# Contraction rows of the attention scores ordered by head parity, and packed q and k loaded by 12 transfers instead of 18

### What does this kernel compute?

```python
qkv = xw @ w_qkv + b_qkv                        # xw: [128 windows, 64, 96], after group norm
q, k, v = heads(qkv)                            # 12 heads of 8 channels
attn = softmax(einsum('wntd,wnsd->wnts', q, k) * SCALE)
out = einsum('wnts,wnsd->wntd', attn, v) @ w_proj + b_proj
x = x + out
x = x + linear_attention(layer_norm(x))         # not touched
x = x + mixture_of_4_experts(layer_norm(x))     # not touched
```

### What does the change do?

The list of the six products is reordered, and the rows of the contraction are laid out as parity, product, channel instead of product, parity, channel. A load now covers two products of one parity: 16 rows of q or of k, of which 8 come from one part and 8 from another (or from the same part, read twice). Each block has 12 such loads of 96 KB; before it had 6 of 96 KB for q and 12 of 48 KB for k.

```diff
-PRODUCTS = ((0, 0), (0, 1), (0, 2), (1, 0), (1, 1), (2, 0))
+PRODUCTS = ((0, 0), (0, 2), (1, 0), (2, 0), (0, 1), (1, 1))
...
-                for slot, (q_part, k_part) in enumerate(PRODUCTS):
-                    at = slot * 2 * HD
-                    load(q_packed[u][at:at + 2 * HD, :, :].rearrange("p h n -> p (h n)"), q_src[q_part], packed_loaded[u])
+                def two_parts(src, first, second, odd):
+
+                    heads = slice(odd * HD, (odd + 1) * HD)
+                    if first == second:
+                        return src[first, heads, :].unsqueeze(0).broadcast_to([2, HD, HP * N])
+                    return src[first:second + 1:second - first, heads, :]
+
+                for pair in range(SLOTS // 2):
+                    (qa, ka), (qb, kb) = PRODUCTS[2 * pair:2 * pair + 2]
                     for odd in range(2):
-                        own = slice(at + odd * HD, at + (odd + 1) * HD)
+                        at = odd * SLOTS * HD + pair * 2 * HD
+                        own = slice(at, at + 2 * HD)
+                        load(q_packed[u][own, :, :].rearrange("p h n -> p (h n)"), two_parts(q_src, qa, qb, odd),
+                             packed_loaded[u])
                         load(k_split[u][own, odd, :, :, :].rearrange("p h w s -> p (h w s)"),
-                             k_src[k_part, odd * HD:(odd + 1) * HD, :], packed_loaded[u])
+                             two_parts(k_src, ka, kb, odd), packed_loaded[u])
...
-                    pe.wait_ge(packed_loaded[u], 16 * 3 * SLOTS * (k + 1))
+                    pe.wait_ge(packed_loaded[u], 16 * 2 * SLOTS * (k + 1))
```

### What does the profiler show before the change?

The page is one execution under the profiler, slowest core; times in us unless marked ns, Lnnn a source line. Parts: engine busy times, 40 slices in busy tenths (PEclk is TensorE's granted clock), DMA queues, the critical chain, the costliest instruction groups (busy, mean ns, idle before and its releaser), DMA issues.

```text
span 711.6 us, 19877 instructions
## 1 busy us (share of the span) xinstructions
PE 636.1 (89%) x6885; PEld 482.7 (68%) x6885; DVE 535.4 (75%) x1368; ACT 472.6 (66%) x843; POOL 92.9 (13%) x144
## 2 busy tenths in 40 slices
PE   3468898999999999999989789999999999999995
PEld 1246676767776677767668677677777777777774
DVE  6674579478977778887766666788778788878875
ACT  1345666566777667777663546877777777777773
POOL 5000121022102222102210211000000000011000
PEclk9997799699999999999995759999999999999999
DMA  4545455336544455454460003122222222222210
GB/s 106 102 99 106 82 108 108 82 61 117 102 100 101 98 88 110 100 101 95 75 107 2 1 12 82 45 59 62 58 57 56 55 55 55 55 55 55 69 41 22
DMA packets 48652, 52.40 MB, mean 74 GB/s; under 512 B 33961, under 2 KB 44011, under 8 KB 47084
## 3 DMA queue, kind: packets, MB, share of 16 engines
q1 hardware_dynamic: 48620, 51.98, 34.7%
HBM read 39.24 MB, written 12.71 MB: 73 GB/s over the span
## 4 chain that ended last, share of the span: by engine, by line
PE 68%; DVE 16%; DMA 5%; issue 4%; SPq 2%; POOL 2%; ACT 2%; DVEq 0%; ACTq 0%; POOLq 0%
PE ps L775 12%; PE ps L777 12%; PE ps L776 12%; DMA k_split<-parts_dram 4%; DVE neg_max L1173 4%; PE ps L647 3%; PE ps L668 3%; PE ps L730 3%; SPq L391 2%; PE ps L700 2%; PE ps L624 2%; PE ps L620 2%; PE ps L740 2%; PE ps L769 2%; PE ps L634 1%
## 5 line engine op out<-in xcount | busy, mean ns | idle before, releaser
L1476 DVE TENSOR_TENSOR hidden_part<-hidden,hidden_part 128x512 fp32r<-128x512 f32 x192 | 139.7, 746 | 53.2 <-ACT hidden_part L1094 40.9
L1093 ACT ACTIVATE hidden<-ps 128x512 f32<-128x512 f32 x192 | 115.1, 600 | 63.2 <-PE ps L777 63.2
L1094 ACT ACTIVATE hidden_part<-ps 128x512 fp32r<-128x512 f32 x192 | 113.9, 593 | 0.0
L975 ACT ACTIVATE probs<-ps 128x768 f32<-128x768 f32 x64 | 51.9, 811 | 54.5 <-PE ps L668 54.5
L775 PE MATMUL ps<-in_part,up_part 97*128 97x512 f32 x192 | 79.0, 411 | 0.0
L775 PE MATMUL ps<-hidden_part,down_part 128*96 128x512 f32 x192 | 76.7, 400 | 1.7 <-DVE hidden_part L1476 1.7
L776 PE MATMUL ps<-in_part,up_part 97*128 97x512 f32 x192 | 76.9, 400 | 0.0
L777 PE MATMUL ps<-in_part,up_part 97*128 97x512 f32 x192 | 76.4, 398 | 0.0
L777 PE MATMUL ps<-hidden_part,down_part 128*96 128x512 f32 x192 | 75.9, 395 | 0.0
L776 PE MATMUL ps<-hidden_part,down_part 128*96 128x512 f32 x192 | 75.4, 392 | 0.0
L1173 DVE TENSOR_REDUCE neg_max<-ps 128x12 f32<-128x768 f32 x64 | 60.9, 951 | 17.4 <-PE ps L647 17.0
(11 more groups left out here) (162 smaller groups left out, 1216.3 us busy)
## 6 DMA issues: line engine op xcount, KB each, us to landing
mix_rows<-mix_dram SPq DMA_DIRECT2D x16, 768.0 KB, 5.0
parts_dram<-parts_room SPq DMA_DIRECT2D x32, 288.0 KB, 2.8
q_packed<-parts_dram SPq DMA_DIRECT2D x96, 96.0 KB
k_split<-parts_dram SPq DMA_DIRECT2D x192, 48.0 KB
x_in<-in_x SPq DMA_DIRECT2D x64, 48.0 KB, 4.4
x_res<-in_x SPq DMA_DIRECT2D x64, 48.0 KB, 4.1
out<-out_sb SPq DMA_DIRECT2D x64, 48.0 KB, 1.9
t_all<-in_L_ffn_w SPq DMA_DIRECT2D x2, 576.0 KB
```

Of the source, the lines that this page charges most:

```text
L975: act.activation(probs[p % 2][:, :, :].rearrange("p (b h) t -> p b (h t)", b=2), pT_ps, ACT.Exp, scale=SCALE).then_inc(probs_ready, 1)
L1093: act.activation(hidden[n % 4][:, :], up_ps[n % 4], ACT.Gelu).then_inc(hidden_ready, 1)
L1094: act.activation(hidden_parts[n % 4][0][:, :], up_ps[n % 4], ACT.Gelu).then_inc(hidden_part1, 1)
L1476: dve.tensor_tensor(hidden_parts[n % 4][1][:, :], hidden[n % 4][:, :], hidden_parts[n % 4][0][:, :].bitcast(F32), ALU.subtract).then_inc(h ...
```

### How long did it take before?

| | |
|---|---|
| median of three runs | 707.9 us |
| the profiled execution, own time | 713.34 us |
| span of the profiled execution | 711.6 us |
| TensorE matmul busy | 636.1 us (89%) |
| VectorE busy | 535.4 us (75%) |
| ScalarE busy | 472.6 us (66%) |
| DMA moved | 52.40 MB, 74 GB/s |
| mean granted TensorE clock | 0.948 |

### Did it help?

New time over old: 1.2307, so slower.

The kernel with the change took 869.21 us (median of 10 runs, 867.67 to 870.83) against 708.69 us for the kernel before (median of 10 runs, 700.21 to 712.69). The ratio is 1.2307, 95% interval 1.2259 to 1.2354: slower by 23%.

The account below looks back on a forecast made before the run. TensorE was taken to bound the stage, with packed loads on the path only at the start and once later. Gains of 0.6 + 0.7 + 1.4 = 2.7 us gave 705.5 us, range 699.5 to 711.5; slower by over 2% had chance 0.04.

Parts of the forecast that it names:

- The step that failed: Packed q and k loads: if 8-row transfers idle half the DMA engines, the 8.94 us landing shrinks; data 4 to 6 us earlier.
- Issues: SyncE: 6 of 18 load issues per block go away, at 0.31 to 0.36 us each; last load out about 2.1 us earlier.
- The start: First block: first scores waited 2.99 us, but VectorE pads keys until 39.65 us, so only about 0.6 us comes through.
- the three waits: Scores waiting on packed loads, 5.1 us in all: 2.99 us yields 0.6, 0.72 goes away, 1.4 may go away.
- The slack: Steady blocks: last k load issued at 168.85 us, scores at 178.22 us; a landing of 8.94 us leaves some 0.4 us.
- The way to slower: Sources repeating or stepping over a part land 2 us later; some 13 blocks wait 1.2 us or more; about 722 us.

Follow-up runs that it names:

- 4 x 4: Against the kernel with the change, each load fetches the 16 rows of one part, as 4 outer steps of 4 rows; 699.64 us (one run).

### Why was the prediction wrong?

The forecast was 705.5 us, a gain of 2.7 us from packed loads that land earlier; measured were 869.21 us against 708.69 us, ratio 1.2307.

**The main cause.** The new loads have a source of two levels with 2 as the outer one (two products, then 8 channels), and each such load was shared out over two DMA engines only; before, the loads of q used 16 and those of k 8. The load of a block then took 25.3 us from its first issue to its landing instead of 14.9 us, every one of the 16 blocks waited for it, and the attention stage became 155.6 us longer. With nothing changed but the order of the two levels of the source (8 steps of 2 rows instead of 2 steps of 8, written 8 x 2 and 2 x 8) the same 12 loads of the same rows landed after 13.6 us and the kernel took 694.48 us; with an outer level of 2 and no repeated row or skipped part it took 869.06 us. The small packets count the engines in every kernel, one packet for each engine that takes part in a load: over the 16 blocks 2688 fewer than before with 2 x 8, 2304 fewer with 4 x 4, 1536 fewer with 8 x 2, which leaves 24, 48 and 96 for the 12 loads of a block.

The Trainium skill states this rule (DMA: Bandwidth & Descriptors, section "Why a DMA increments its semaphore by 16 and not by 1"): of the slowest dimension longer than one in each of the two access patterns, the largest number up to 16 that divides both is the number of engines, and only these post their part of the completion of a load that SyncE issues. The packet counts here agree for 16, 8, 4 and 2 engines. The page's section "Rules for kernel authors" warns of just this case, "a leading zero-stride broadcast of c copies"; here a leading level of 2 did the same without a zero stride (869.06 us).

**The step that failed.** "If a transfer of 8 rows leaves half of the DMA engines idle", I wrote, then transfers of 16 rows shorten the landing, and the data may be there 4 to 6 us earlier. The thought was the right one (engines per load) with the wrong measure: I counted the rows of the load, not the outer level of its source, which stood in the diff as `broadcast_to([2, HD, HP * N])` and as a slice of two parts. The landing after the last issue went from 8.94 us to 18.12 us, and the whole load from 14.9 to 25.3 us: 10.4 us later and not 4 to 6 us earlier. With 12 loads of 16 rows in one level the load took at most 13.1 us, the first scores no longer waited, and the kernel took 695.02 us; it measures time alone, since its buffers hold other rows than the scores need.

**Issues.** I took 12 issues of 0.31 to 0.36 us each, with the last one 2.1 us earlier. A load with a two-level source took SyncE 0.59 us here, so the last of a steady block went out 7.1 us after the first (184.79 to 191.93 us), later than the 6.0 us of the first block before, and not earlier. This did not cost the time: with 8 x 2 the last issue went out 7.8 us after the first (24.21 to 32.02 us), and the load landed after 13.6 us all the same.

**What was right.** The scores seldom waited before (5.1 us in all, in three waits). The start came out as forecast: with 8 x 2 VectorE's first maxima of the scores began at 39.68 us instead of 40.30 us, the 0.6 us that the sum had for the start, and of the three waits only 1.4 us of the first was left. Whether 2.7 us in all were gained can't be read from the times, 694.48 us beside 696.02 and 704.20 us for the kernel before.

**The slack** of the steady blocks was put at 0.4 us. That counted from the end of the last issue (168.85 us), while the 8.94 us of landing count from its start; counted alike it is about 0.8 us, and the ring gives the same. The ring is load, first scores, their maximum, third part of k, store, next load: 14.9 + 6.0 = 20.9 us in a block of 21.74 us. Slack of that size should have decided the chances: a load that lands later by more than that is paid for in each of the blocks, while one that lands earlier gains only the few waits at the start.

**The way to slower** that I named (a source that repeats a part or steps over one lands 2 us later, 722 us) had the right place and the wrong reason and size: neither the repeat nor the step cost anything that shows (869.06 us without them, 869.21 us with them), and the landing came 9 to 10 us later. A chance of 0.04 for slower was far too low for a diff that changes the shape of every transfer on that ring.

**The lower clock** is a consequence and not the cause. TensorE's busy time rose by 61.5 us (636.1 to 697.6) with the mean granted clock at 0.832 after 0.948; in a steady block it ran at 0.50 (1.2 of 2.4 GHz) after its wait for the load and at 1.00 at the end. Nearly all of that fills time in which TensorE would have waited for the load; only the first scores lie on the ring, 0.86 us instead of 0.47 us, some 6 us in 16 blocks.

### What carries over to other kernels?

Before merging small transfers, read the outer level of both access patterns: a merge that put a short level of 2 or 4 in front put the whole transfer on that few engines, and swapping the levels (here 8 x 2 for 2 x 8) cost only longer issues (0.65 us) where the order of the rows was free. A falling mean share of the DMA engines together with a chain that runs through DMA, and a drop in the number of small packets at equal bytes, told it from the page alone. And ask for each load how much slack it has per turn of the loop: with 0.8 us of slack in 21.7 us this one cost 15 times its delay, 160.5 us for 10.4 us.

### What did the runs show of the hardware that was not expected?

An engine's share of a load has a cost of its own: 24 loads of 8 rows landed 6.7 us later than 12 loads of 8 x 2 rows, with equal rows per engine and an equal time of issuing, 0.56 us for each further share. The packets show it too. These are the first 6 us or so of loading in four kernels (packets, MB, share of the 16 engines' time): 24 loads of 8 rows (26 to 32 us), 12 of 8 x 2 (25.6 to 31.6 us; 8 steps in the outer level, 2 rows in each), 12 of 4 x 4 (26 to 32 us), and the kernel after (12 of 2 x 8, 25 to 31 us):

```profile
q1 hardware_dynamic: 128, 0.39, 50.9%
```

```profile
q1 hardware_dynamic: 170, 0.72, 48.3%
```

```profile
q1 hardware_dynamic: 90, 0.45, 22.6%
```

```profile
q1 hardware_dynamic: 45, 0.25, 10.4%
```

The shares are near 8, 8, 4 and 2 engines of 16. Without the small packets these are 64, 117, 74 and 41 rows of 6 KB, so a row took 0.76, 0.40, 0.29 and 0.24 us of an engine's time. With 12 loads of 16 rows on 16 engines it was 0.72 us (141 rows from 26 to 32 us; the share passes 100%, as a packet counts whole in the stretch where it starts):

```profile
q1 hardware_dynamic: 269, 0.87, 106.4%
```

So the time of a row goes with how many rows an engine gets of one load (1, 2, 4, 8, and 1), and not with how many engines work: with 8 engines it was 0.76 us in one kernel and 0.40 us in the other. Four engines were nearly enough: the kernel with 4 x 4 took 699.64 us with 7.0 us of waits for the load.

The kernels with 12 loads on 8 or 16 engines took 693.76 to 696.21 us, the kernel before 696.02 to 709.90 us. The spread of the latter goes with TensorE's clock: the mean granted clock was 0.978 in its run of 696.02 us and 0.968 in that of 704.20 us, and 0.978 to 0.985 with 8 x 2. At 0.978 the kernel before and the one with 8 x 2 are within 1.1 us of each other. What the lower clock costs one block can be read within the profiled run of the kernel before (windows of two blocks, at a granted clock of 1.00 and of 0.78 in the mean): 25.76 us instead of 21.75 us.

```profile
84.41:106.16 21.75, 20.03 (x356) 15.40 (x355) 17.64 (x63) 15.50 (x28) 3.84 (x6) 1.00 0.52 102
130.65:156.41 25.76, 24.58 (x355) 19.49 (x355) 17.89 (x62) 15.40 (x27) 3.84 (x6) 0.78 0.43 84
```

Whether the lighter loads are what keeps the clock up was not tried and stays open.
